# Infini's mask and row maximum in one VectorE instruction, and the wide layer's early keys and values as fp32r products of split halves

## What was changed

Infini joins the layers whose mask and row maximum are taken by one fused VectorE instruction for each tile of queries; the mask matmuls go. The early keys and values are computed as three fp32r products of rounded halves of the weights (split by GpSimd) and of the contexts (rounded by ScalarE, the rest by VectorE). The splitting of the wide layer's query weights moves from the cross attention's output step to Infini's, two buffers now lie in tiles of the wide layer, and most offsets in WHEN are new.

```diff
@@ -49,7 +48,7 @@
 }
 PIECES = 4
 CONSTANTS = [("ident", 128), ("blocks", D + H), ("iota", 8), ("strip_one", 1)]
-BARRED = (GEO,)
...
@@ -83,34 +82,36 @@
 
 WHEN = {
     INFINI: {
-        "keys_values": -2.018, "keys_values_later": 1.994, "enter": -6.535, "ones": -59.307, "enter_scale": -6.09,
-        "enter_columns": -4.98, "constants": -5.278, "prepare": -4.659, "parts": -4.386, "recall": -3.21,
-        "project": -3.875, "remember": -2.496, "answer": -2.21, "maxima0": -3.408, "maxima1": -2.661,
-        "turn_max": -2.281, "exps1": -1.485, "exps0": -1.419, "values": -0.193, "normalise": 0.383, "merge": 4.136,
-        "output": 5.115, "scale": 5.899, "to_columns": 6.919,
+        "split_ctx": -0.57439, "split_weights": -4.42139, "split_later": 1.01388, "keys_values": -1.55741,
+        "keys_values_later": 1.33334, "enter": -7.30867, "ones": -54.42662, "enter_scale": -5.90785,
+        "enter_columns": -5.30064, "constants": -5.64869, "prepare": -4.80399, "parts": -4.4698, "recall": -2.97975,
+        "project": -3.54581, "remember": -2.30461, "answer": -2.00385, "maxima0": -3.07761, "maxima1": -2.68422,
+        "turn_max": -2.10459, "exps1": -1.44199, "exps0": -1.03433, "values": 0.12527, "normalise": 0.51828,
+        "merge": 3.99499, "output": 4.6794, "scale": 5.07559, "to_columns": 5.88358,
     },
     CROSS: {
-        "prepare": -2.563, "parts": -4.368, "project": -3.74, "maxima1": -3.301, "maxima0": -2.451,
-        "turn_max": -2.038, "exps1": -1.411, "exps0": -1.213, "values": -0.309, "normalise": 0.288, "merge": 3.9,
-        "output": 5.672, "scale": 6.036, "to_columns": 6.758,
+        "prepare": -2.08314, "parts": -4.25818, "project": -3.62639, "maxima1": -2.70149, "maxima0": -1.94216,
+        "turn_max": -1.55857, "exps1": -0.93913, "exps0": -0.6725, "values": 0.22829, "normalise": 0.47313,
+        "merge": 5.13201, "output": 5.89116, "scale": 6.47616, "to_columns": 7.31285,
     },
...
@@ -150,6 +151,10 @@
             for n in range(NSEG - 1):
                 for name in ("recall", "remember", "answer"):
                     step(name, n, n)
+            steps.append((when["keys_values"] + NG * u * when["keys_values_later"] + when["split_ctx"], "split_ctx", c, 0))
+            if u == 0:
+                for g in range(NG):
+                    steps.append((when["split_weights"] + g * when["split_later"], "split_weights", c, g))
             for g in range(NG):
                 steps.append((when["keys_values"] + (NG * u + g) * when["keys_values_later"], "keys_values", c, g))
             if u == 0:
@@ -278,8 +283,8 @@
         consts = sb("consts", [P, CW])
         split_high = sb("split_high", [P, SW], F32R)
         split_low = sb("split_low", [P, SW], F32R)
-        whole = sb("whole", [P, PIECES, SW // PIECES])
-        wk_wv = sb("wk_wv", [P, 2, H * HD])
+        kv_high = sb("kv_high", [P, 2, H * HD], F32R)
+        kv_low = sb("kv_low", [P, 2, H * HD], F32R)
 
...
@@ -331,6 +332,8 @@
 
         X = each("x", [P, QT, D])
         ctxT = each("ctxT", [P, S])
+        ctx_high = sb("ctx_high", [P, S], F32R)
+        ctx_low = sb("ctx_low", [P, S], F32R)
         xn = each("xn", [P, QT, D])
         xnT_late = each("xnT", [P, S + 1])
         xnT = [late[:, 1:S + 1] for late in xnT_late]
@@ -346,6 +349,7 @@
         ctx_rows = [*mixed[0:2], *(m[:].rearrange("p (t d) -> p t d", t=QT) for m in mixedT[0:2])]
         wide_mixed = sb("wide_mixed", [P, QT, H * HD])
         wide_mixedT = sb("wide_mixedT", [P, PAIRS, S])
+        whole = wide_mixedT[:, 0:PIECES, :]
 
         sigT = two("sigT", [P, 2, S])
         sig_e = sb("sig_e", [P, 2, S])
@@ -481,7 +488,7 @@
             for u in range(1, B):
                 load(u)
             for k in range(2):
-                sp.dma_start(wk_wv[:, k, :], ctx_weights[:, k * H * HD:(k + 1) * H * HD]).then_inc(wk_wv_loaded, 16)
+                sp.dma_start(wide_mixed[:, k, :], ctx_weights[:, k * H * HD:(k + 1) * H * HD]).then_inc(wk_wv_loaded, 16)
             for i in range(INFINI + 1, LAYERS):
                 sp.dma_start(table[i][:], tables[i]).then_inc(table_loaded[i], 16)
             for n in range(PIECES):
@@ -536,6 +543,13 @@
             def turn(o, i, idn):
                 return pe.transpose(o, i, idn)
 
+            def thrice(o, stationary, moving):
+
+                (sh, sl), (mh, ml) = stationary, moving
+                mm(o, sh, mh, stop=False)
+                mm(o, sh, ml, start=False, stop=False)
+                return mm(o, sl, mh, start=False)
+
             def enter(seen, u):
 
                 if u == 0:
@@ -607,17 +621,21 @@
 
             def keys_values(seen, u, c, g):
 
-                pe.wait_ge(psa_taken, a_after["enter", u, 0])
-                if c == 0 and g == 0:
-                    pe.wait_ge(wk_wv_loaded, 32)
+                if g == 0:
+                    pe.wait_ge(ctx_split, u + 1)
+                if u == 0:
+                    pe.wait_ge(kv_weights_split, 4 * (g + 1))
+                ctx_parts = ctx_high, ctx_low
                 o = a_slot(seen)
                 for p in range(2):
-                    w = (2 * g + p) * P
-                    last = mm(o[:, p * S:(p + 1) * S], wk_wv[:, 0, w:w + P], ctxT[u][:])
+                    w = slice((2 * g + p) * P, (2 * g + p + 1) * P)
+                    last = thrice(o[:, p * S:(p + 1) * S], (kv_high[:, 0, w], kv_low[:, 0, w]), [part[:] for part in ctx_parts])
                 last.then_inc(psa_ready, 1)
                 o = a_slot(seen)
+                w = slice(g * S, (g + 1) * S)
                 for t in range(QT):
-                    last = mm(o[:, t * S:(t + 1) * S], ctxT[u][:, t * P:(t + 1) * P], wk_wv[:, 1, g * S:(g + 1) * S])
+                    last = thrice(o[:, t * S:(t + 1) * S], [part[:, t * P:(t + 1) * P] for part in ctx_parts],
+                                  (kv_high[:, 1, w], kv_low[:, 1, w]))
                 last.then_inc(psa_ready, 1)
 
             def channel(seen, u, c):
@@ -704,10 +715,10 @@
                         of, at = slice(s * SEG, (s + 1) * SEG), s // 2 * SEG
                         for j in range(2):
                             strip = slice((2 * t + j) * STRIP, (2 * t + j + 1) * STRIP)
-                            mm(banks[j][segment(s), at:at + SEG], qk[strip, 0, of].bitcast(F32), qk[strip, 1, of].bitcast(F32),
-                               start=s < 2, stop=False)
-                    for j in range(2):
-                        mm(banks[j][:, 0:QT * SEG], ident16[:], masks16[:, 0, :], start=False).then_inc(psv_ready, 1)
+                            last = mm(banks[j][segment(s), at:at + SEG], qk[strip, 0, of].bitcast(F32),
+                                      qk[strip, 1, of].bitcast(F32), start=s < 2, stop=s >= 2)
+                            if s == NSEG - 1:
+                                last.then_inc(psv_ready, 1)
                     return
                 for tile in range(QT):
                     q = slice(tile * P, (tile + 1) * P)
@@ -1063,6 +1074,10 @@
                 elif what == "compose":
                     o = a_job(seen)
                     act.activation(geo_weights[:].rearrange("p k d -> p (k d)"), o[:, 0:2 * D], ACT.Copy).then_inc(psa_taken, 1)
+                elif what == "split_ctx":
+                    if c:
+                        act.wait_ge(psa_ready, a_after["keys_values", c - 1, NG - 1])
+                    act.activation(ctx_high[:], ctxT[c][:], ACT.Copy).then_inc(ctx_high_done, 1)
                 elif what == "keys_values":
                     keys_values(seen, c, g)
                 elif what == "channel":
@@ -1125,6 +1140,16 @@
                         for late, share in enumerate((W(FFN, mu), one_less_mu[:, k:k + 1])):
                             pool.tensor_scalar(channel_weights[:, k, late, :], W(FFN, w), share, None, ALU.mult).then_inc(
                                 channel_weights_made, 1)
+                if what == "split_weights":
+
+                    if g == 0:
+                        pool.wait_ge(wk_wv_loaded, 32)
+                    for k in range(2):
+                        w = slice(g * S, (g + 1) * S)
+                        pool.tensor_copy(kv_high[:, k, w], wide_mixed[:, k, w]).then_inc(kv_weights_split, 1)
+                        pool.wait_ge(kv_weights_split, 4 * g + 2 * k + 1)
+                        pool.tensor_tensor(kv_low[:, k, w], wide_mixed[:, k, w], kv_high[:, k, w].bitcast(F32),
+                                           ALU.subtract).then_inc(kv_weights_split, 1)
                 if what == "constants":
                     zeros(*combineT[0:2], *max_strips)
                 if what == "enter" or (what == "output" and c // B < LAYERS - 1):
@@ -1134,7 +1159,7 @@
                     pool.tensor_scalar(var_eps[u][:], meanvar[u][:, :, 1], LN_EPS, None, ALU.add).then_inc(var_shifted, 1)
                     pool.wait_ge(var_shifted, n)
```

(45 more changed lines are left out.)

## The computation

```python
# Infini, inside one segment of 64 tokens: a causal mask, then softmax
scores = jnp.matmul(q, jnp.swapaxes(k, -2, -1)) * inv_sqrt_dk
scores = jnp.where(causal, -jnp.inf, scores)
A_dot = jnp.matmul(jax.nn.softmax(scores, axis=-1), v)
...
# wide cross attention: keys and values of the context, 16 heads of 64
w_k: (128, 16 * 64)    w_v: (128, 16 * 64)
k = ctx_1024 @ w_k     v = ctx_1024 @ w_v
```

## Baseline

| what | value |
|---|---|
| median of 3 runs | 447.21 us (446.72 to 447.27) |
| profiled execution | 448.44 us, span 446.7 us |
| busy over the span | PE 415.8 us (93%), DVE 341.0 (76%), ACT 282.9 (63%), POOL 159.8 (36%) |
| from 20 to 120 us | PE busy 99.10, DVE 76.22, ACT 62.79, POOL 47.05 |
| from 120 to 175 us | PE busy 53.67, DVE 49.00, ACT 44.42, POOL 5.67 |
| chain that ended last | PE 74%, DVE 18%, ACT 4%, issue 2% |
| group: Infini's reductions, 128x128, x64 | busy 15.6 us, 286 ns each |
| group: mask matmuls, bf16, x64 | busy 9.4 us, 231 ns each |
| contexts' transposed tiles, a VectorE instruction of 128x256 | about 420 ns |

### One profiled run, no edit

One profiled execution on the slowest core, in us unless ns is written; L12 is line 12 of the kernel. 1 busy time (PEld: TensorE's weight loads), 2 busy tenths in 40 slices (PEclk: granted clock), 3 DMA queues, 4 the chain that ended last, 5 costly groups with the idle time before them and its releaser, 6 DMA issues.

```text
span 446.7 us, 11245 instructions
## 1 busy us (share of the span) xinstructions
PE 415.8 (93%) x4092; PEld 318.2 (71%) x4092; DVE 341.0 (76%) x1156; ACT 282.9 (63%) x755; POOL 159.8 (36%) x300
## 2 busy tenths in 40 slices
PE   4699999999999999998889999998999999999886
PEld 3477777777776767675767768766778778688665
DVE  5466878787988998988897899995874965864834
ACT  2347575756889876745343566776887696785822
POOL 3024555454200401001132224443764663554531
PEclk9999999999999999999996999999999999999999
DMA  7811111111112110160000000000022121121001
GB/s 220 351 50 51 49 48 51 48 48 49 49 48 85 58 49 2 48 237 1 1 1 1 1 1 3 1 3 0 22 77 95 48 94 48 49 94 50 1 1 47
DMA packets 10084, 24.39 MB, mean 55 GB/s; under 512 B 944, under 2 KB 4912, under 8 KB 9904
## 3 DMA queue, kind: packets, MB, share of 16 engines
q1 hardware_dynamic: 10032, 23.69, 14.7%
HBM read 14.77 MB, written 8.91 MB: 53 GB/s over the span
## 4 chain that ended last, share of the span: by engine, by line
PE 74%; DVE 18%; ACT 4%; issue 2%; POOL 0%; POOLq 0%; DVEq 0%; ACTq 0%
PE ps L534 62%; PE ps L537 12%; DVE ps L1302 3%; DVE xn L1201 2%; DVE max_strips L1306 2%; DVE wide_max L1290 1%; DVE combine L1262 1%; ACT pq L1020 1%; DVE hidden_a L1274 1%; DVE hidden_b L1278 1%; DVE max_strips L1302 1%; DVE sigT L1240 1%; DVE qk_low L1228 1%; DVE strips L1313 1%; ACT sig_e L970 1%
## 5 line engine op out<-in xcount | busy, mean ns | idle before, releaser
L534 PE MATMUL ps<-strips 32*64 32x64 f32 (+2 forms) x1152 | 68.8, 279 | 9.0 <-DVE max_strips L1302 3.2
L1097 POOL TENSOR_TENSOR pq<-pq,wide_shares 128x1024 f32<-128x1024 f32 x32 | 60.9, 1906 | 40.8 <-DVE wide_shares L1337 40.8
L534 PEld LDWEIGHTS ps<-strips 32*128 32x128 f32 (+1 forms) x1152 | 47.0, 164 | 33.9 <-issue 11.1
L1020 ACT ACTIVATE pq<-ps,wide_max 128x256 f32<-128x256 f32 x128 | 59.1, 482 | 15.5 <-DVE wide_max L1290 15.4
L1306 DVE TENSOR_REDUCE max_strips<-ps 128x2 f32<-128x128 f32 (+1 forms) x128 | 56.1, 484 | 14.5 <-PE ps L534 13.8
L1032 ACT ACTIVATE pt<-ps 128x256 f32<-128x256 f32 (+1 forms) x128 | 54.1, 492 | 18.7 <-PE ps L534 17.2
L1134 POOL TENSOR_SCALAR var_eps<-meanvar 128x2 f32<-128x2 f32 x24 | 5.3, 223 | 149.8 <-DVE meanvar L1193 149.8
L1290 DVE TENSOR_REDUCE wide_max<-ps 128x2 f32<-128x512 f32 x64 | 40.9, 681 | 10.7 <-PE ps L534 10.6
L1342 DVE COPY pt<-ps 128x512 f32<-128x512 f32 x48 | 31.7, 682 | 19.6 <-PE ps L537 19.3
L993 ACT ACTIVATE strips<-ps,consts 128x512 fp32r<-128x512 f32 x48 | 33.0, 688 | 15.8 <-PE ps L534 14.6
L1302 DVE CUSTOM_DVE_ANT_0 ps<-ps,masks 128x128 f32<-128x128 f32 (+1 forms) x128 | 41.5, 390 | 0.8 <-PE ps L534 0.8
(11 more groups left out here) (159 smaller groups left out, 898.5 us busy)
## 6 DMA issues: line engine op xcount, KB each, us to landing
kept<-pq SPq DMA_DIRECT2D x16, 512.0 KB, 2.6
kv<-kept SPq DMA_DIRECT2D x16, 512.0 KB, 3.2
table<-in_table SPq DMA_DIRECT2D x1, 1412.0 KB, 10.8
wk_wv<-in_ctx_weights SPq DMA_DIRECT2D x2, 512.0 KB, 6.5
x<-in_x SPq DMA_DIRECT2D x4, 128.0 KB, 3.6
table<-in_table SPq DMA_DIRECT2D x1, 512.0 KB, 10.9
whole<-in_to_split SPq DMA_DIRECT2D x4, 128.0 KB, 9.9
out<-x SPq DMA_DIRECT2D x4, 128.0 KB, 1.8
```

Source lines behind the costliest of these rows:

```text
L534: return pe.matmul(o, l, r, start=start, stop=stop)
L1020: last = act.activation(PQ[i % 2][:, j, tile, :], s_bank(n)[:, tile * S:(tile + 1) * S], ACT.Exp, bias=wide_max[i % 2][:, tile, j:j + 1], ...
L1097: pool.tensor_tensor(e, e, share[:, :, None].to_broadcast([P, 2 * QT, S]), ALU.mult).then_inc(shared, 1)
```

## Forecast, written ahead of the run

TensorE was taken as the limit in the first 200 us, VectorE close behind. Three quarters of the 8.3 us leaving TensorE were counted: 447.2 - 6.2 = 441 us, 8 times in 10 between 434 and 448.5; faster 0.74.

## Measured

Change in run time: +1.7%.

The changed kernel takes 454.86 us (452.71 to 457.08, four runs) against 447.03 us before: ratio 1.0172, 95% interval [1.0143, 1.02]. It is 7.8 us slower. Its four runs came in pairs, at 452.7 and 457.0 us; the profiled execution is one of 457.08 us, with a span of 455.0 us.

The account below looks back on a forecast made before the run.

Parts of the forecast that it names:

- the other shifted offsets I take as worth nothing on average: Whole schedule: the new offsets other than those of the early keys and values neither gain nor cost time on average.
- Keys and values early, cross attention left to VectorE: Cross attention: VectorE, already at 87 to 92%, is left to set the pace; some freed TensorE time turns into waits.
- What leaves TensorE, 8.3 us: First 200 us: fp32r keys and values take 4.5 us off TensorE, the dropped mask matmuls 3.8 us.
- I count three quarters of the 8.3 us: Whole kernel: of TensorE's freed 8.3 us, 6.2 us come off the time, the rest turning into waits.
- VectorE's 11 us: Infini: the fused instruction adds 0.17 us for each of 64 strips, 11 us; VectorE reaches about 87% from 20 to 120 us.
- The slower case I named: Infini: VectorE sets the pace, TensorE waits, nothing of the 8.3 us is kept, about 451 us; slower overall 0.19.

Follow-up runs that it names:

- six kernels with a filled start: Kernel before, changed kernel and four mixes of mask, products and offsets, each with five unread f32 matmuls in TensorE's idle start: 444.22 to 457.3 us.

## Looking back

### Why the prediction was wrong

The main cause of the slower time is the new table of offsets, that is the order in which the engines walk the steps of Infini and the cross attention. With the offsets of before put back and both parts of the change kept, the kernel takes 446.66 us, the same as before (ratio 0.999 [0.9965, 1.0015]), where the changed kernel is 1.7% slower (454.86 us). I forecast 441 us, faster.

**The step that failed first: "the other shifted offsets I take as worth nothing on average".** They were the largest term. With a few matmuls whose result nobody reads put at the start of both kernels, so that the clock rises at 6 us, the new offsets alone take the kernel from 444.2 to 457.3 us. In the traces 11.6 us of it are there by the eighth layer output (209.8 us against 198.2), and 12.0 at the end of the wide layer. About half of the 11.6 us is waiting: TensorE is idle 5.3 us more, 4.6 of them from 150 to 200 us. The rest is busy time, and 4.9 us of it come from one pair of steps. The scores for Infini's two steps of exponentials use different strips of 32 rows of the array; side by side, as in the old order, eight such matmuls take 0.38 us, and parted, as in the new one, four take 0.37 us. The same 128 matmuls of this kind were busy 8.4 us with the old offsets and 14.0 with the new ones (14.7 in the changed kernel). I priced the two arithmetic changes only, and the order not at all. That the offsets are the cause is shown by putting them back; the split into these two shares is read from the traces.

**Keys and values early, cross attention left to VectorE: right in direction, mis-sized.** I let this cost a quarter of the gain, about 2 us. In the changed trace TensorE is idle 6.6 us from 150 to 200 us, before 1.9; that is 4.7 us. It is not the keys' place alone either: with the keys late again under the new order the four runs took 464 to 480 us, and TensorE and VectorE both had idle time from 50 to 150 us. No offset was put back by itself other than those of the keys, so the share of each stays open.

**What leaves TensorE, 8.3 us: right in price.** The fp32r products start 0.12 us apart once the clock is up (45.41 to 45.53 us), as forecast. Under the new offsets adding both parts takes 8.2 us off (457.3 to 449.1); that the sum fits is luck in part, as the mask gives 6.0 of it where I forecast 3.8, and the products 2.2 where I forecast 4.5.

**"I count three quarters of the 8.3 us": failed.** Under the old offsets the two parts together give nothing (445.3 against 444.2 us with the added matmuls at the start, and 446.66 against 446.8 without). With them at the start, TensorE's busy time fell by 5.4 us (416.3 to 410.9), and its idle time from 26 to 150 us grew from 0.9 to 5.3 us, nearly all of it in waits for VectorE (the feature maps of the memory, the memory's update, the mixed heads, the maxima). A busy share of 99% did not mean that TensorE alone set the pace: the ends of matmuls are modelled 0.28 us long while their starts lie 0.12 us apart, so short waits hide in it, and VectorE stood close behind.

**VectorE's 11 us: near in price, not the cause of the slower time.** At 64 columns the fused instruction starts its successor 0.18 us later, estimated 0.19, and the first of a step 0.12 to 0.15. With the mask alone moved to it, under the old offsets, VectorE's busy time grew by 7.8 us (340.9 to 348.7) and the kernel went from 444.2 to 446.7 us. The slower case I named, that VectorE's load in Infini takes away all of the gain, is what happens under the old offsets as a draw, not as a loss; its 451 us was not added up from anything, as with nothing of the 8.3 us kept the time would be that of before. Under the new offsets taking the mask out of VectorE again made the kernel slower (455.1 against 449.1 us).

**A term I did not have: the clock's rise.** In the profiled execution the granted clock rose at 40.4 us in place of 26.6, and TensorE ran 82 matmuls between the two where it ran 193: half of 13.8 us is 6.9 us in that execution. It is the smaller share of the result: with the added matmuls at the start of both kernels 4.9 of the 7.8 us are still there, and with f32 keys under the new offsets the clock rose at 25.9 us and the kernel took 456.7 us. With fp32r keys under the old offsets it rose at 26.9 us. So in these traces it takes the products and the new offsets together to bring the late rise. Each of these is one traced execution; how much of the median the rise carries, and whether the changed kernel's runs at 452.7 us had an earlier one, stays open.

### What to carry to other kernels

Where a diff rewrites a static schedule, price the schedule as a term of its own, with a wide range, and make the old order with the new arithmetic the first experiment. Look first for steps that share an engine side by side, as two that use different rows of the array do: parting them cost 4.9 us here without a single wait, and only the busy time of their group shows it. Time taken from the busiest engine is only worth something if the next engine has room in that stage: here, with TensorE at 99% and VectorE at 76% over a stage, TensorE's busy time fell by 5.4 us and 4.4 us came back as waits. Work without dependences, such as the early keys, can fill a stage's waits; moving it earlier takes it from a later one.

### What the runs showed of the hardware

- TensorE's rate has two levels, seen in distances of 256-column fp32r products of 0.21 and 0.12 us. The first rise came at 26.6 us before and at 40.4 us after; from 20 us to that rise the changed kernel's TensorE was busy 20.40 us of 20.40 by the profile, and ran at half rate.
- Two f32 matmuls of 512 columns and three of 256 in TensorE's idle start brought the rise to 6 to 11 us and made the kernel before faster by 0.9% [0.5%, 1.2%], although in five of the six kernels with a filled start the clock fell again at 13 to 18 us, for 7 to 10 us; with the mask alone it stayed up until 207 us.
- Where TensorE waits often the clock falls in mid-kernel: with the late keys at 35.8, 52.8 and 110.9 us, for 3.4 or 6.8 us each. The Trainium skill, "TensorE: Matmul & The Clock Gate", "HAM oscillation", says that idle gaps between matmuls bring the clock down again. This trace agrees that waits come first, but they were short: in the 10 us ahead of each fall TensorE was busy 7.6, 9.3 and 8.9 us, and its longest single wait was 1.9, 0.4 and 0.4 us.
- Matmuls that use different strips of 32 rows run at the same time: eight of 32 rows and 128 columns over four strips took 0.38 us up to the next instruction, four over two strips 0.37 us.
- The fused instruction is two in the trace, the operation and a read of the accumulator of 0.14 us; start to start they cost 0.18 us at 64 columns and 0.25 us at 128 in a stream, the first of a stream less (0.12 to 0.15 us at 64).
